# Second experts: rows gathered by a token table made on PE, results added to the output rows by accumulating scatters

## The diff under test

The sorted list in DRAM goes. From the row numbers the routing makes, for each of the 20 tiles, a column of 128 token numbers: one-hot rows for the place in the tile, one-hot columns for the tile, multiplied on PE and summed over the batches. Empty places get a valid flag of zero and the number of some token in a full tile. The residual `x2` goes to the output and the normalised rows to `ln_rows` during the second attention, batch by batch. The expert stage gathers its rows with `tile_token` (GpSimd, two tiles ahead) and adds its results to the output rows with an accumulating scatter per tile, each waiting for the landing of the one before; results of empty places are multiplied by zero. The third stage is gone, and GpSimd's and VectorE's loops over tiles are unrolled.

```diff
                     b, k = masked_slot(slot)
+                    if b is not None and in_range(b - 1) and k == M_UNITS - 1:
+                        sp.wait_ge(m_out, b)
+                        sp.dma_start(prog.out[b - 1], prog.x2[:, b - 1, :]).then_inc(out_stored, 16)
+                        sp.wait_ge(v_norm5, b)
+                        sp.dma_start(prog.ln_rows[(b - 1) * T:b * T], prog.kept[:, b - 1, :]).then_inc(kept_stored, 16)
...
                 ins.then_inc(pe_count, 1)
+                pe.wait_ge(v_tile_hot, 1)
+                for m in range(NG):
+                    pe.wait_ge(v_place_hot, m + 1)
+                    for j in range(G):
+                        ins = nc.tensor.matmul(ps_acc[:, 0:TILES1], place_hot[m % 2][:, j, :], past_edge[:, m * G + j, :],
+                                               start=(m == 0 and j == 0), stop=(m == NG - 1 and j == G - 1))
+                    ins.then_inc(pe_table, 1)
+                pe.wait_ge(v_valid, 1)
+                nc.tensor.matmul(ps_acc[:, 32:32 + TILES1], last_row[:], prog.tile_valid[:], start=True, stop=True
+                                 ).then_inc(pe_full, 1)
...
-                step(nc.vector.tensor_copy(prog.row1[:], rowf[:]))
-                assert counted[0] == prog.route1_rows
+                ve.wait_ge(v_tab_consts, 1)
+                step(nc.vector.tensor_tensor(past_edge[:], rowf[:].unsqueeze(2).broadcast_to([T, B, TILES1]),
+                                             tile_edge[:].unsqueeze(1).broadcast_to([T, B, TILES1]), ALU.is_ge))
+                step(nc.vector.tensor_reduce(tile_of[:], past_edge[:], AX.X, ALU.add))
+                step(nc.vector.scalar_tensor_tensor(place[:], tile_of[:], -float(E1_ROWS), rowf[:], ALU.mult, ALU.add))
+
+                def places(m):
+                    if m >= 2:
+                        ve.wait_ge(pe_table, m - 1)
+                    nc.vector.tensor_tensor(place_hot[m % 2], prog.w("place_no")[0:T].unsqueeze(1).broadcast_to([T, G, P]),
+                                            place[:, m * G:(m + 1) * G].unsqueeze(2).broadcast_to([T, G, P]), ALU.is_equal
+                                            ).then_inc(v_place_hot, 1)
+
+                places(0)
+                step(nc.vector.tensor_tensor(past_edge[:], prog.w("tile_no")[0:T].unsqueeze(1).broadcast_to([T, B, TILES1]),
+                                             tile_of[:].unsqueeze(2).broadcast_to([T, B, TILES1]), ALU.is_equal))
+                nc.vector.tensor_tensor(past_edge[:], past_edge[:], tok_one[:].unsqueeze(2).broadcast_to([T, B, TILES1]),
+                                        ALU.mult).then_inc(v_tile_hot, 1)
+                for m in range(1, NG):
+                    places(m)
...
                 step(nc.vector.tensor_copy(prog.tile_expert[:], tile_f[0:1]))
+                ve.wait_ge(pe_table, NG)
+                nc.vector.tensor_copy(table[:], ps_acc[:, 0:TILES1]).then_inc(v_table, 1)
+                ve.wait_ge(v_table, 1)
+                step(nc.vector.tensor_scalar(prog.tile_token[:], table[:], -1.0, 0.0, ALU.add, ALU.max))
+                nc.vector.tensor_scalar(prog.tile_valid[:], table[:], 0.0, None, ALU.is_gt).then_inc(v_valid, 1)
+                ve.wait_ge(pe_full, 1)
+                step(nc.vector.tensor_tensor(full_token[:], ps_acc[:, 32:32 + TILES1], table[:], ALU.mult))
+                step(nc.vector.tensor_reduce(stand_in[:], full_token[:], AX.X, ALU.max))
+                step(nc.vector.tensor_scalar(fill[:], table[:], 0.0, stand_in[:, 0:1], ALU.is_equal, ALU.mult))
+                step(nc.vector.scalar_tensor_tensor(put[:], fill[:], -1.0, table[:], ALU.add, ALU.add))
+                step(nc.vector.tensor_copy(prog.tile_put[:], put[:]))
...
-                for b in range(B):
-                    g.indirect_dma_start(prog.expert_in, bass.IndirectOffsetOnAxis(prog.row1[:, b:b + 1], 0),
-                                         prog.kept[:, b, :], None).then_inc(scattered, 16)
-                g.wait_ge(scattered, B * 16)
...
-                def body(n, last):
-                    for s in range(2):
-                        earlier(g, pe_xt[s], n)
-                        g.dma_start(xe[s][:], prog.expert_in.rearrange("(c p) d -> c p d", p=P)
-                                    [bass.ds(n * 2 + (s - 2), 1)].rearrange("c p d -> p (c d)")).then_inc(rows_in[s], 16)
+                def gather(t):
+                    s = t % 2
+                    if t >= 2:
+                        g.wait_ge(pe_xt[s], t // 2)
+                    g.indirect_dma_start(xe[s][:], None, prog.ln_rows,
+                                         bass.IndirectOffsetOnAxis(prog.tile_token[:, t:t + 1], 0)).then_inc(rows_in[s], 16)
+
+                def add_rows(t):
+                    s = t % 2
+                    g.wait_ge(v_out[s], t // 2 + 1)
+                    if t > 0:
+                        g.wait_ge(added, 16 * t)
+                    g.indirect_dma_start(prog.out.rearrange("b t d -> (b t) d"),
+                                         bass.IndirectOffsetOnAxis(prog.tile_put[:, t:t + 1], 0),
+                                         ye[s][:], None, compute_op=ALU.add).then_inc(added, 16)
+
+                for t in range(2):
+                    gather(t)
+                for t in range(TILES1):
+                    if t + 2 < TILES1:
+                        gather(t + 2)
+                    add_rows(t)
+                g.wait_ge(added, TILES1 * 16)
...
-                        nc.vector.tensor_tensor(ye[s][:], ps_out[s][:, 0:D], b2[s][:], ALU.add).then_inc(v_out[s], 1)
+                    nc.vector.tensor_scalar(b2_valid[s][:], b2[s][:], valid, None, ALU.mult).then_inc(v_bias[s], 1)
+                    ve.wait_ge(v_bias[s], n)
+                    ve.wait_ge(pe_down[s], n)
+                    if t >= 2:
+                        ve.wait_ge(added, 16 * (t - 1))
+                    nc.vector.scalar_tensor_tensor(ye[s][:], ps_out[s][:, 0:D], valid, b2_valid[s][:], ALU.mult, ALU.add
+                                                   ).then_inc(v_out[s], 1)
...
-            def _(g):
-
-                for b in range(B):
-                    g.indirect_dma_start(got[:, b, :], None, prog.expert_out,
-                                         bass.IndirectOffsetOnAxis(prog.row1[:, b:b + 1], 0)).then_inc(got_in[b // G], 16)
-
-            @block.vector
-            def _(ve):
-                for k in range(NG):
-                    here = slice(k * G, (k + 1) * G)
-                    ve.wait_ge(got_in[k], 16 * G)
-                    nc.vector.tensor_tensor(acc[:, here], got[:, here], prog.x2[:, here], ALU.add).then_inc(v_out, 1)
```

More of the change, by code:

```diff
@@ L76 @@
     ("slot_spare", SLOTS0 // T), ("tile_floor", E1 * MAX_E1_TILES), ("tile_no", TILES1), ("prefix_keep", E1 * B),
+    ("place_no", P),
 ]
@@ L179, in host_layout @@
         "tile_no": row(np.arange(TILES1, dtype=np.float32)),
+        "place_no": row(np.arange(P, dtype=np.float32)),
         "prefix_keep": row(np.tile((np.arange(B) > 0).astype(np.float32), E1)),
@@ L256, in __init__ @@
         self.row_token = dram("row_token", [SLOTS0 + N * TOPK, 2], I32)
-        self.expert_in = dram("expert_in", [TILES1 * E1_ROWS, D])
-        self.expert_out = dram("expert_out", [TILES1 * E1_ROWS, D])
         self.x_sum = dram("x_sum", [N + CAP, D])
         self.x[3] = self.x_sum[0:N].rearrange("(b t) d -> b t d", t=T)
-        self.route1_rows = 13
-        self.row1 = nc.alloc_sbuf_tensor("row1", [T, B], I32)
         self.tile_expert = nc.alloc_sbuf_tensor("tile_expert", [1, TILES1], I32)
+        self.tile_token = nc.alloc_sbuf_tensor("tile_token", [P, TILES1], I32)
+        self.tile_put = nc.alloc_sbuf_tensor("tile_put", [P, TILES1], I32)
+        self.tile_valid = nc.alloc_sbuf_tensor("tile_valid", [P, TILES1], F32)
         self.packed = nc.alloc_sbuf_tensor("packed_sb", [P, TOTAL], F32)
@@ L1092, in stage_layer1 @@
             sem(n) for n in ("v_top", "v_arg", "v_argf", "v_hot", "v_bf", "pe_count", "v_count"))
-        zero_set, zeroed, scattered = sem("zero_set"), sem("zeroed"), sem("scattered")
+        kept_stored, out_stored = sem("kept_stored"), sem("out_stored")
+        v_tile_hot, v_place_hot, pe_table, v_table = (sem(n) for n in ("v_tile_hot", "v_place_hot", "pe_table", "v_table"))
+        v_tab_consts, v_valid, pe_full = sem("v_tab_consts"), sem("v_valid"), sem("pe_full")
         stats = sbuf("stats", [T, G, 6])
@@ L1163, in stage_layer1 @@
         tile_f = sbuf("tile_f", [T, TILES1])
-        zeros = sbuf("zeros", [P, D])
+        tile_edge = sbuf("tile_edge", [T, TILES1])
+        tok_one = sbuf("tok_one", [T, B])
+        past_edge = sbuf("past_edge", [T, B, TILES1])
+        tile_of = sbuf("tile_of", [T, B])
+        place = sbuf("place", [T, B])
+        place_hot = [xh[:, 2 * s:2 * s + 2, :].rearrange("t g d -> t (g d)").rearrange("t (g p) -> t g p", g=G)
+                     for s in range(2)]
+        table = sbuf("table", [P, TILES1])
```

(52 more changed lines are left out.)

1 line of the change is left out of this document (removed).

## What the kernel has to compute

```python
x = x + _L1_ffn_ref(_layernorm(x, axis=-1), L1_ffn_gate_w, L1_ffn_gate_b, L1_ffn_expert_bias,
                    L1_ffn_w1, L1_ffn_b1, L1_ffn_w2, L1_ffn_b2)
# in _L1_ffn_ref: gate_logits = einsum('bsd,ed->bse', x, gate_w) + gate_b + expert_bias
# the expert with the largest gate logit takes the token:
#     relu(x @ w1[e] + b1[e]) @ w2[e] + b2[e],   x of 256 columns, 1024 hidden units
```

## The kernel as it stood

| what | before |
|---|---|
| time, median of 3 runs | 1769.85 us (1769.07 to 1772.64) |
| profiled execution, its own time | 1773.58 us |
| its span | 1771.5 us |
| PE busy | 1483.0 us (84%) |
| VectorE busy | 781.7 us (44%) |
| ScalarE busy | 696.2 us (39%) |
| GpSimd busy | 461.7 us (26%) |
| DMA, mean over the span | 144 GB/s |
| DMA, 1700 to 1720 us | 344 GB/s, the DMA engines 1.00 busy |
| granted clock of PE, 1560 to 1580 us / 1600 to 1720 us / 1740 to 1760 us | 0.50 / 1.00 / 0.52 |

### Its profile

How to read it: one execution, slowest core, us unless ns; L and a number is a source line. 1 busy time by engine, 2 the same in 40 slices (tenths; PEclk the granted TensorE clock), 3 DMA queues, 4 the chain that set the end, 5 groups by cost and what they waited for, 6 DMA issues and landing times. The chain is left out here.

```text
span 1771.5 us, 30415 instructions
## 1 busy us (share of the span) xinstructions
PE 1483.0 (84%) x11654; PEld 1116.7 (63%) x11654; DVE 781.7 (44%) x2196; ACT 696.2 (39%) x1472; POOL 461.7 (26%) x437
## 2 busy tenths in 40 slices
PE   3989887589888899999999935898699999819992
PEld 2556554366666667888888823555466676519991
DVE  4665662356676332222222225776466676411111
ACT  1543543556656311222222212556565556403330
POOL 0221210001233544666666410111101111040003
PEclk9999998689999899999999967999899999959996
DMA  6433422977675214778777634455666667139992
GB/s 247 131 94 118 149 89 87 168 124 136 118 124 95 80 30 116 193 199 202 200 198 195 145 107 98 99 126 126 110 132 114 111 115 121 22 114 361 343 340 82
DMA packets 255033, 254.98 MB, mean 144 GB/s; under 512 B 117532, under 2 KB 228468, under 8 KB 249396
## 3 DMA queue, kind: packets, MB, share of 16 engines
q1 hardware_dynamic: 210868, 222.04, 49.6%
q0 software_dynamic: 41152, 28.50, 8.7%
q10 hardware_dynamic: 2880, 2.62, 0.4%
HBM read 195.67 MB, written 57.20 MB: 143 GB/s over the span
## 5 line engine op out<-in xcount | busy, mean ns | idle before, releaser
L2643 PE MATMUL cross_ps_score<-cross_q,cross_k 128*128 128x250 f32 x1024 | 223.5, 376 | 0.8 <-DVE cross_q L3063 0.8
L2643 PEld LDWEIGHTS cross_ps_score<-cross_q,cross_k 128*128 128x128 f32 x1024 | 195.5, 191 | 23.9 <-DVE cross_q L3063 1.0
L3072 DVE TENSOR_TENSOR cross_prob<-cross_act_,cross_ps_score 128x250 f32<-128x250 f32 x128 | 53.2, 416 | 268.3 <-ACT cross_act_ L2786 268.3
L3151 POOL DMA_INDIRECT x_sum<-cross_ye,cross_token x64 | 128.6, 2010 | 80.6 <-ACT cross_ye L2792 68.5
L2813 DVE TENSOR_REDUCE cross_nmax<-cross_ps_score 100x2 f32<-100x722 f32 x128 | 111.8, 902 | 72.3 <-PE cross_ps_score L2420 67.5
L1656 ACT ACTIVATE layer_parts<-layer_ps_prob 128x400 f32<-128x400 f32 (+1 forms) x192 | 97.0, 508 | 103.7 <-PE layer_ps_prob L1479 102.1
L2673 ACT ACTIVATE cross_prob<-cross_ps_prob 128x400 f32<-128x400 f32 (+1 forms) x192 | 96.2, 507 | 101.2 <-PE cross_ps_prob L2453 99.6
L2655 PE MATMUL cross_ps_prob<-cross_val,cross_prob 128*125 128x256 f32 x512 | 115.8, 379 | 0.0
L2786 ACT ACTIVATE cross_act_<-cross_ps_score 128x250 f32<-128x250 f32 x128 | 48.6, 380 | 167.6 <-PE cross_ps_score L2643 166.3
L2655 PEld LDWEIGHTS cross_ps_prob<-cross_val,cross_prob 128*125 128x125 f32 x512 | 93.5, 188 | 12.8
L3141 POOL DMA_INDIRECT cross_xe<-ln_rows,cross_token x64 | 79.8, 1247 | 81.7 <-PE cross_ps_misc L2629 57.4
(11 more groups left out here) (404 smaller groups left out, 2941.4 us busy)
## 6 DMA issues: line engine op xcount, KB each, us to landing
experts_w<-in_w SPq DMA_DIRECT2D x40, 1024.0 KB
k_stack<-mixer_part SPq DMA_DIRECT2D x32, 541.5 KB, 3.9
cross_k<-in_wg SPq DMA_DIRECT2D x32, 512.0 KB
cross_k<-in_wu SPq DMA_DIRECT2D x32, 512.0 KB
cross_val<-in_wd SPq DMA_DIRECT2D x32, 512.0 KB
layer_stacks<-k_stack SPq DMA_DIRECT2D x32, 270.8 KB
cross_k<-k_stack SPq DMA_DIRECT2D x27, 270.8 KB
mixer_ctx<-in_ctx_t POOLq DMA_DIRECT2D x16, 361.0 KB, 3.8
```

Of the source, the lines that this page charges most:

```text
L2643: ins = nc.tensor.matmul(ps_pre[m][:, side, 0:CAP], w[s][:, k, m * P:(m + 1) * P], xt[s][:, k, :], start=(k == 0), stop=(k == KD - 1))
L3151: g.indirect_dma_start(prog.x_sum, bass.IndirectOffsetOnAxis(token[:, 2 * e + t:2 * e + t + 1], 0), ye[s][:, t, :], None, compute_op=ALU.a ...
```

## Measured

The edit saved 1.2% of the run time.

The changed kernel takes 1749.59 us (median of 4 runs, 1743.13 to 1753.52) against 1770.8 us (1769.07 to 1772.64) for the kernel before: a ratio of 0.9879, 95% interval 0.9858 to 0.9899, so 21 us faster. The profiled execution is the fastest of the four (1743.13 us, span 1741.3 us). Run again, unaltered, the changed kernel took 1750.5 us, with a span of 1748.2 us in its trace.

What follows compares the result with a forecast made beforehand. Head and tail were taken as idle PE waiting on GpSimd issues, the tiles as PE full with DMA 99% busy. From 1769.85 us, 41 saved (head 15, tail 26) and 17 given back make 1746 us, range 1730 to 1765.

Steps and rivals of the forecast that it cites:

- The head: Row numbers to expert stage start: sixteen scatters give way to a table, stage start at 1568, 15 us saved.
- the table, put at 10 us: In the routing: some ten VectorE steps, sixteen small fp32 matmuls of 0.2 to 0.3 us, seven short steps; 10 us.
- The tail: Behind the last tile: one accumulating scatter and the closing leave about 9 us of 35, 26 us saved.
- The middle: The 20 expert tiles: added DMA work and serial adds give back 10 to 22 us, taken as 17 us.
- the term of 10 to 22 us: In the 20 tiles: 1.1 us more DMA work each, 22 us, against at most 12 us of slack.
- The price of the two new transfers: Per tile, a gather and an accumulating scatter cost 1.78 us of DMA time, replacing small queues' 0.67 us.
- a second pull: In the tiles: serial adds, each waiting for the landing before, also lengthen the middle; no separate size.
- the way to the other side: In the tiles: landing 7.5 us plus issue 2 us sets a 9.5 us pitch, 45 us more, 1774 us; slower 0.10.
- The extra output and row stores cost nothing: In the layer before the expert stage: the added stores are spread over it and cost nothing.

Runs made afterwards that it cites:

- either half of the change: Kernel before with only the token table and gathers (1761.04 us), or with only the accumulating scatters and no third stage (1757.45 us).

## Review

### Why the prediction was right, and where its reasons were not

The change makes the kernel 21 us faster (ratio 0.9879), because the sixteen scatters ahead of the last experts' tiles go (12 us) and so do the store, the sixteen gathers and the output stores behind them (24 to 26 us). Of that 10 to 15 us are lost again inside the tiles, where each add of results waits for the landing of the one before, and about 5 us in the attention ahead. The forecast was 1746 us, a range of 1730 to 1765, and faster with a chance of 0.86; measured were 1749.59 us.

- **The head, forecast at -15 us, was -12.0 us, and -10.3 us with what it moves.** The way was right: sixteen scatters on GpSimd, one issue behind the other, made the stage wait 27.0 us behind the row numbers, and the table needs 15.0 us. The mis-sized term is the table, put at 10 us and measured at 12.5: an fp32 matmul is two records on PE of 0.22 us each, so the forecast's 0.2 to 0.3 us was the price of one record, and the sixteen took 7.0 us at the low clock where 3.2 to 4.8 us had been set. In bf16 they are 16 records in four groups of 0.32 us. What the forecast left out: the first tile's rows now come by a gather, and the first hidden matmul starts 7.1 to 7.5 us into the stage instead of 5.6 to 5.7.
- **The tail, forecast at -26 us, was -24 to -26 us.** One accumulating scatter and the closing take 8.7 us; storing, sixteen gathers, the sum and the output stores took 32.6 to 34.9 us.
- **The middle, forecast at +17 us, was +9.7 and +14.9 us in two traces, but not for the reason that stood first.** (The first trace is of the fastest execution, the second of one near the median.) The forecast priced the new transfers by their share of the DMA engines' time, 10 to 22 us in all, and took those engines for full, at 99% busy. That step failed: with two adds in flight instead of one, the same bytes per tile, the same landing time (7.3 us) and the queues' shares at 101% of the stretch, the 20 tiles took 148.2 us against 148.0 and 148.3 before the change: the term of 10 to 22 us measured nothing. The price of the two new transfers, 1.78 us a tile taken from the first experts' stage, was too high besides: in that run they filled 16.8% of 110 us, 1.2 us a tile. A share of busy time near one was no sign that the DMA engines set the pace. That 17 us came near is luck: it was added up from a cost that did not arise.
- **The cause is the wait of each add for the landing of the one before,** which the forecast named as a second pull without a number of its own and as the way to the other side (a chain of 9.5 us per tile, 1774 us). Under full queues an add lands 7.2 us after its issue (median; 6.9 us in the second trace) and the next is issued 0.8 us later: 7.7 to 8.0 us, against 7.25 us of PE work. The adds of the two traces started 7.74 and 8.06 us apart on average. The chain was over-sized there by counting the issue of 2 us beside the landing; issue is 1.6 us and part of the 7.2. With that wait alone moved to two tiles back the kernel took 1739.24 us, 10 us less (tiles 152.8 us in its trace; 148.2 us with rows three tiles ahead and four result buffers besides). With the adds made plain writes, which land in 6.3 us, the chain is 7.1 us and the tiles 147.6 us; with half of the weight traffic left out an add lands in 4.1 us, the chain is 4.9 us, and the tiles are again 147.6 us. Asking for the rows earlier, by itself or with more result buffers, gained nothing (1748.85 and 1748.83 us): the chain then reached PE through the result buffers. Without the adds, with the gathers alone, the tiles took 147.5 us; with the adds alone 169.8 us (the slowest of four executions). A stop of PE costs more than its length: after 1.88 us of idle time the granted clock was 0.72 over 6 us, and a pass took 5.31 us instead of 3.62.
- **"The extra output and row stores cost nothing" was wrong for the row stores.** The stage ahead grew from 515 to 520 us. 1.5 to 2.8 us of it come from the sync engine's queue, where the wait for a batch's normalised rows stood ahead of the load of the next keys: with the stores behind that load the drift between the first and the last batch was gone (0.8 us of it in the run with all changes together), with the output stores alone it had not been there. The rest, 1.0 to 3.7 us, is there in all traces of changed kernels before the second attention's batches begin, with either half of the change too, where nothing was edited but a few short VectorE operations at the start. What makes it was not tried and stays open.
- So the total came out near because errors of both signs met: 3 us less from the head, up to 2 us less from the tail, 1.7 us of later first rows and 5 us in the attention against 2 to 7 us less lost in the middle. The rest is spread: the two traces of the kernel before lie 6.5 us apart in one stretch that was not edited.

The Trainium skill, DMA: Bandwidth & Descriptors, says under "Latency and other measured facts" that the fixed part of a transfer is mostly the receipt from the target memory and gets smaller with less load on it. The traces agree in direction: an add of 128 rows landed in 7.2 us beside the full weight traffic and in 4.1 us beside half of it. The same page says under "Rules for kernel authors" that another write to the same bytes which lands while an accumulating transfer is under way is lost, and asks to wait for the earlier transfer. That is a reason to wait between adds that share rows, and only those; no run here shows such a loss, and in the run with two adds in flight the table was made so that no two of them share a row.

With the wait two tiles back, four result buffers, rows three tiles ahead, the stores behind the load and the table in bf16 the kernel took 1732.92 us, a ratio of 0.9789 (0.9767 to 0.9812) to the kernel before.

### What to carry to other kernels

A chain of transfers in which each waits for the landing of the one before has a pitch of its own, landing under the load of that stage plus the time to the next issue; set it beside the compute per step before anything else, and if it is longer, lift the wait for those transfers that share no bytes instead of adding buffers behind it. A DMA share near 100% beside a compute engine that never waits says that transfers are always open; here it did not say that no more fit in, as a gather and an accumulating scatter per tile did in place of a plain load and store; what decides is whether an engine waits for them. A store that must wait for a late result does not belong ahead of a load on the same queue.

### What the runs showed of the hardware that was not expected

- An accumulating scatter of 128 rows of 1 KB took 1.59 us of GpSimd to issue and 7.2 us to land under full queues; a plain one 0.99 and 6.3 us. The accumulating scatters of the first experts' stage had taken 2.0 us to issue.
- The shares of the DMA queues' packets add up to more than 100% of a stretch (84.1% and 16.8%), so packets of several queues overlap on an engine in this view; the indirect queue's share rose from 17.0% to 28.2% over the same 110 us when half of the weight traffic beside it was left out.
- The landing of an add varied from 3.8 to 9.7 us within one stage of the changed kernel (median 7.0 over all twenty, the last three, when the weight loads were over or nearly so, 3.8 to 3.9); plain scatters took 2.4 to 7.5 us.
